# Low token parts on TensorE and ScalarE, second norms on GpSimd, and a later weight maximum in a WKV and mixture-of-experts kernel

**Trace summary.** The page is one execution under the profiler, slowest core; times in us unless marked ns, Lnnn a source line. Parts: engine busy times, 40 slices in busy tenths (PEclk is TensorE's granted clock), DMA queues, the critical chain, the costliest instruction groups (busy, mean ns, idle before and its releaser), DMA issues.

```text
span 760.0 us, 9771 instructions
## 1 busy us (share of the span) xinstructions
PE 700.2 (92%) x3362; PEld 339.8 (45%) x3362; DVE 499.5 (66%) x837; ACT 391.5 (52%) x632; POOL 98.0 (13%) x112
## 2 busy tenths in 40 slices
PE   3466579989999999999999999999999999999998
PEld 2355454434444444444444444444444444444443
DVE  6999966997765665576556655665576556544443
ACT  5679866826546544644365445544454456334430
POOL 2455481201100200020001000010002000000000
PEclk9997669999999999999999999999999999999999
DMA  9300005201100300030002000110011000000112
GB/s 317 129 1 0 1 1 160 90 1 56 55 1 1 111 0 1 2 110 1 1 1 97 14 1 0 65 47 0 0 55 55 0 0 0 1 0 1 56 68 98
DMA packets 17108, 30.44 MB, mean 40 GB/s; under 512 B 800, under 2 KB 2984, under 8 KB 17072
## 3 DMA queue, kind: packets, MB, share of 16 engines
q1 hardware_dynamic: 16896, 29.89, 11.2%
q10 hardware_dynamic: 176, 0.09, 0.0%
HBM read 25.78 MB, written 4.19 MB: 39 GB/s over the span
## 4 chain that ended last, share of the span: by engine, by line
PE 81%; DVE 9%; ACT 3%; issue 3%; DMA 1%; POOL 1%; SPq 0%; DVEq 0%; ACTq 0%; POOLq 0%
PE ps L1552 14%; PE ps L1553 14%; PE ps L1554 14%; PE ps L1578 11%; PE ps L1580 11%; PE ps L1582 11%; DVE arena_t L912 2%; DMA xa<-in_x_dram 1%; DVE arena_t L922 1%; DVE ps L904 1%; PE ps L1493 1%; PE ps L1494 1%; PE ps L1495 1%; DVE arena_y L1110 1%; DVE bn L877 1%
## 5 line engine op out<-in xcount | busy, mean ns | idle before, releaser
L1552 PE MATMUL ps<-arena_y,arena_v 128*128 128x512 f16 x512 | 194.1, 379 | 2.7 <-DVE xa L1241 2.7
L1553 PE MATMUL ps<-arena_y,arena_v 128*128 128x512 f16 x512 | 194.0, 379 | 0.0
L1554 PE MATMUL ps<-arena_y,arena_v 128*128 128x512 f16 x512 | 194.0, 379 | 0.0
L1291 DVE SCALAR_TENSOR_TENSOR arena_v<-arena_t,scale,arena_v 128x512 f16<-128x512 f32 x112 | 86.5, 772 | 118.2 <-ACT arena_v L818 118.2
L1241 DVE SCALAR_TENSOR_TENSOR xa<-ps,rwd,xa 128x512 f32<-128x512 f32 x128 | 95.7, 748 | 66.7 <-PE ps L1554 66.1
L814 ACT ACTIVATE arena_t<-arena_t,bias,gsc 128x512 f32<-128x512 f32 x84 | 68.2, 812 | 100.6 <-DVE arena_t L1327 53.2
L818 ACT ACTIVATE arena_v<-arena_t,scale 128x512 f16<-128x512 f32 x112 | 81.1, 724 | 4.9
L1552 PEld LDWEIGHTS ps<-arena_y,arena_v 128*128 128x128 f16 x512 | 50.1, 98 | 63.9 <-DVE xa L1241 3.1
L1554 PEld LDWEIGHTS ps<-arena_y,arena_v 128*128 128x128 f16 x512 | 50.1, 98 | 60.4
L1553 PEld LDWEIGHTS ps<-arena_y,arena_v 128*128 128x128 f16 x512 | 50.1, 98 | 60.0
L581 POOL TENSOR_TENSOR arena_s<-stage 128x512 f32<-128x512 f32 x7 | 8.9, 1271 | 370.3 <-DMA stage<-in_L_ffn_w_dram 344.9
(11 more groups left out here) (218 smaller groups left out, 1129.8 us busy)
## 6 DMA issues: line engine op xcount, KB each, us to landing
stage<-in_L_ffn_w_dram SPq DMA_DIRECT2D x15, 1024.0 KB, 5.2
arena_v<-in_ctx_dram SPq DMA_DIRECT2D x4, 1024.0 KB, 14.0
out_dram<-xa SPq DMA_DIRECT2D x16, 256.0 KB, 2.0
xa<-in_x_dram SPq DMA_DIRECT2D x3, 1024.0 KB, 12.0
xa<-in_x_dram SPq DMA_DIRECT2D x4, 256.0 KB, 3.4
stage<-in_L_ffn_w_dram SPq DMA_DIRECT2D x4, 256.0 KB, 3.7
b2b<-in_L_ffn_b_dram SPq DMA_DIRECT2D x2, 256.0 KB, 7.0
b1rows<-in_L_ffn_b_dram ACTq DMA_DIRECT2D x1, 64.0 KB
```

The source lines that it names most:

```text
L1291: nc.vector.scalar_tensor_tensor(hl[:, n, f, :], g32[:, slot, :], scale[:, par, HID:HID + 1], hh[:, n, f, :], ALU.mult, ALU.subtract).then ...
L1552: nc.tensor.matmul(psB[t], hid_h, w2h[:, par, f, :], start=(f == 0), stop=False)
L1553: nc.tensor.matmul(psB[t], hid_h, w2l[:, par, f, :], start=False, stop=False)
L1554: last = nc.tensor.matmul(psB[t], hid_l, w2h[:, par, f, :], start=False, stop=(f == FT - 1))
```

**Timings so far.**

| | before |
|---|---|
| time, median of 3 runs | 762.71 us (762.46 to 762.71) |
| time of the profiled execution | 761.74 us |
| its span | 760.0 us |
| TensorE matmul busy | 700.2 us (92%) |
| VectorE busy | 499.5 us (66%) |
| ScalarE busy | 391.5 us (52%) |
| GpSimd busy | 98.0 us (13%) |
| mean granted TensorE clock | 0.973 of full |

**Reference program.**

```python
def _layernorm(x, axis=-1, eps=1e-05):
    m = jnp.mean(x, axis=axis, keepdims=True)
    v = jnp.var(x, axis=axis, keepdims=True)
    return (x - m) / jnp.sqrt(v + eps)
...
        def _wkv(time_decay, time_first, k, v):
            w = -jnp.exp(time_decay)
            u = time_first
...
            def step(carry, kv_t):
                aa, bb, pp = carry
                kt, vt = kv_t
                ww = u + kt
                q = jnp.maximum(pp, ww)
                e1 = jnp.exp(pp - q)
                e2 = jnp.exp(ww - q)
                y_t = (e1 * aa + e2 * vt) / (e1 * bb + e2)
...
    def _L0_ffn_ref(hidden_states, gate_w, w1, b1, w2, b2):
...
        TOP_K = 2
        b, s, d = hidden_states.shape
        x = hidden_states.reshape(-1, d)
        router_logits = x @ gate_w.T
        _, sel = jax.lax.top_k(router_logits.sum(axis=0), TOP_K)
        rw = jax.nn.softmax(router_logits[:, sel].astype(jnp.float32), axis=1)
...
        w1s, b1s = (w1[sel], b1[sel])
        w2s, b2s = (w2[sel], b2[sel])
        h = jax.nn.gelu(jnp.einsum('nd,kdf->knf', x, w1s) + b1s[:, None, :])
        y = jnp.einsum('knf,kfd->knd', h, w2s) + b2s[:, None, :]
        out = jnp.einsum('nk,knd->nd', rw, y)
        return out.reshape(b, s, -1)
    x = x + _L0_xattn_ref(8, 256, 512, L0_xattn_time_decay, L0_xattn_time_first, _layernorm(x, axis=-1), ctx_2048)
    x = x + _L0_ffn_ref(_layernorm(x, axis=-1), L0_ffn_gate_w, L0_ffn_w1, L0_ffn_b1, L0_ffn_w2, L0_ffn_b2)
    return x
```

**Modification.** Four things are changed. For tiles 0 to 5 the low part no longer comes from one VectorE instruction: TensorE subtracts the high part from the turned tile in its bank, with four matmuls by a scaled negative identity, and ScalarE copies what is left out as f16 (tiles 6 to 15 keep VectorE). The second norm of all tiles is GpSimd's, where tiles 0 to 8 were ScalarE's, and the small products for ScalarE's bias go. Of the ten sums that GpSimd formed for token row 0, four stand in the last steps of the routing instead of five, three follow behind it, and three are VectorE's, one behind the maximum of the second weight tile and two ahead of the maximum of the first down weights. In plain, the maximum of the next chunk's w1 stands behind the collection of tile 1 and one token sum stands behind that of tile 0.

```diff
--- before.py
+++ after.py
@@ -122,6 +122,7 @@
         x3l = sb("x3l", [P, CT // 2, GT], F16)
         identh = sb("identh", [P, P], F16)
         nidenth = sb("nidenth", [P, P], F16)
+        nidentx = sb("nidentx", [P, P], F16)
         eps = sb("eps", [P, 1], F32)
         b1T = sb("b1T", [P, E, DFF // P], F32)
         gT = sb("gT", [P, CT, E], F32)
@@ -137,7 +138,6 @@
         ssq = sb("ssq", [P, TILES], F32)
         lnv2 = sb("lnv2", [P, TILES], F32)
         rs2 = sb("rs2", [P, TILES], F32)
-        nmr2 = sb("nmr2", [P, TILES], F32)
         logits = sb("logits", [P, TILES, E], F32)
         tot = sb("tot", [P, E], F32)
         top = sb("top", [P, 8], F32)
@@ -270,12 +270,13 @@
         sq_done = sem("sq_done")
         lnv2_done = sem("lnv2_done")
         rs2_ready = sem("rs2_ready")
-        nmr2_ready = sem("nmr2_ready")
         x2n_pool = sem("x2n_pool")
-        x2n_act = sem("x2n_act")
         x2T_ready = sem("x2T_ready")
         xh_ready = sem("xh_ready")
-        xl_ready = sem("xl_ready")
+        xl_act = sem("xl_act")
+        xl_dve = sem("xl_dve")
+        rest_ready = sem("rest_ready")
+        c_idx = sem("c_idx")
         lg_mm = sem("lg_mm")
         lg_done = sem("lg_done")
 
@@ -339,13 +340,17 @@
 
         assert LAG_TURN_Y >= LAG_RATIO + CT - 1
         STEPS = TILES + LAG_LOGIT
-        ACT_NORMS = TILES - LAG_NORM + 1
+        ACT_LOWS = 6
+
+        def wait_low(eng, count):
+
+            if count > 0:
+                eng.wait_ge(xl_act, min(count, ACT_LOWS))
+            if count > ACT_LOWS:
+                eng.wait_ge(xl_dve, count - ACT_LOWS)
 
         def wait_x2n(eng, t):
-            if t < ACT_NORMS:
-                eng.wait_ge(x2n_act, t + 1)
-            else:
-                eng.wait_ge(x2n_pool, t - ACT_NORMS + 1)
+            eng.wait_ge(x2n_pool, t + 1)
 
         def y_bank(t):
 
@@ -520,11 +525,6 @@
                 nc.gpsimd.tensor_scalar(x2n[:, t % 2, :], xa[:, t, :], nm[:, t:t + 1], rs2[:, t:t + 1],
                                         ALU.add, ALU.mult).then_inc(x2n_pool, 1)
 
-            def second_shift(t):
-                pool.wait_ge(rs2_ready, t + 1)
-                nc.gpsimd.tensor_tensor(nmr2[:, t:t + 1], nm[:, t:t + 1], rs2[:, t:t + 1],
-                                        ALU.mult).then_inc(nmr2_ready, 1)
-
             def first_norm(t):
                 g, j = divmod(t, GB)
                 pool.wait_ge(nmr_ready, g + 1)
@@ -550,7 +550,7 @@
 
                 if n == 0:
                     pool.wait_ge(num_done, TILES)
-                    pool.wait_ge(xl_ready, TILES // 2)
+                    wait_low(pool, TILES // 2)
                 wait(pool, xf_ready, n - (n in (1, 4)))
                 out, plus, minus, op = form_sum(0, n)
                 nc.gpsimd.tensor_tensor(out, plus, minus, op).then_inc(xf_ready, 1)
@@ -558,20 +558,15 @@
             for s in range(STEPS):
                 if at(s, LAG_RATIO) is not None:
                     ratio(at(s, LAG_RATIO))
-                if at(s, LAG_STATES) is not None:
+                if at(s, LAG_STATES) == TILES - 1:
+                    denominator(TILES - 1)
+                if at(s, LAG_NORM) is not None:
+                    second_norm(at(s, LAG_NORM))
+                if at(s, LAG_NORM) is not None and TILES - 6 <= at(s, LAG_NORM) < TILES - 2:
+                    token_form(at(s, LAG_NORM) - (TILES - 6))
+                if at(s, LAG_STATES) is not None and at(s, LAG_STATES) < TILES - 1:
                     denominator(at(s, LAG_STATES))
-                t = at(s, LAG_RESIDUAL)
-                if t is not None and t < ACT_NORMS:
-                    second_shift(t)
-                t = at(s, LAG_NORM)
-                if t is not None and t >= ACT_NORMS:
-                    second_norm(t)
-                if t is not None and TILES - 6 <= t < TILES - 1:
-                    token_form(t - (TILES - 6))
-            for n in range(5, 8):
-                token_form(n)
-            pool.wait_ge(l_ready, TOPK)
-            for n in range(8, 10):
+            for n in range(4, 7):
                 token_form(n)
 
             def weight_forms(c):
@@ -655,11 +650,10 @@
                     nc.scalar.activation(rs2[:, t:t + 1], lnv2[:, t:t + 1], ACT.Exp,
                                          scale=-0.5).then_inc(rs2_ready, 1)
 
-            def second_norm(t):
-                act.wait_ge(nmr2_ready, t + 1)
-                wait(act, x2T_ready, t - 1)
-                nc.scalar.activation(x2n[:, t % 2, :], xa[:, t, :], ACT.Identity,
-                                     scale=rs2[:, t:t + 1], bias=nmr2[:, t:t + 1]).then_inc(x2n_act, 1)
+            def low(t):
+                act.wait_ge(rest_ready, t + 1)
+                nc.scalar.activation(xl[:, :, t * P:(t + 1) * P], psX[t % 2].rearrange("p (k n) -> p k n", k=CT),
+                                     ACT.Copy, scale=X_SCALE).then_inc(xl_act, 1)
 
             def high(t):
                 act.wait_ge(x2T_ready, t + 1)
@@ -679,14 +673,14 @@
             first_rstd(1)
             nc.scalar.activation(identh[:, :], ident[:, :], ACT.Copy).then_inc(c_idh, 1)
             nc.scalar.activation(nidenth[:, :], ident[:, :], ACT.Copy, scale=-1.0).then_inc(c_idh, 1)
+            nc.scalar.activation(nidentx[:, :], ident[:, :], ACT.Copy, scale=-1.0 / X_SCALE).then_inc(c_idx, 1)
             for s in range(STEPS):
                 if at(s, LAG_HIGH) is not None:
                     high(at(s, LAG_HIGH))
                 if at(s, 0) is not None:
                     keys(at(s, 0))
-                t = at(s, LAG_NORM)
-                if t is not None and t < ACT_NORMS:
-                    second_norm(t)
+                if at(s, LAG_LOW) is not None and at(s, LAG_LOW) < ACT_LOWS:
+                    low(at(s, LAG_LOW))
                 g, j = s // GB + 1, s % GB
                 if g < NG:
                     first_norm(g * GB + j)
@@ -937,7 +931,7 @@
                 dve.wait_ge(xh_ready, t + 1)
                 nc.vector.scalar_tensor_tensor(xl[:, :, t * P:(t + 1) * P],
                                                psX[t % 2].rearrange("p (k n) -> p k n", k=CT), X_SCALE,
-                                               xh[:, :, t * P:(t + 1) * P], ALU.mult, ALU.subtract).then_inc(xl_ready, 1)
+                                               xh[:, :, t * P:(t + 1) * P], ALU.mult, ALU.subtract).then_inc(xl_dve, 1)
 
             def logit(t):
                 dve.wait_ge(lg_mm, t + 1)
@@ -1000,7 +994,7 @@
                     terms(u)
                 if n < TILES:
                     aggregate(n)
-                if at(s, LAG_LOW) is not None:
+                if at(s, LAG_LOW) is not None and at(s, LAG_LOW) >= ACT_LOWS:
                     low(at(s, LAG_LOW))
                 if u is not None:
                     states(u)
@@ -1103,11 +1097,12 @@
                 nc.vector.scalar_tensor_tensor(low_out, part, scale[:, par, W1:W1 + 1], high_out,
                                                ALU.mult, ALU.subtract).then_inc(w1l_ready, 1)
 
-            def token_form(n):
-
-                wait(dve, xf2_ready, n - (n in (1, 4)))
-                out, plus, minus, op = form_sum(1, n)
-                nc.vector.tensor_tensor(out, plus, minus, op).then_inc(xf2_ready, 1)
+            def token_form(k, n):
+
+                done = (xf_ready, xf2_ready)[k]
+                wait(dve, done, n - (n in (1, 4)))
+                out, plus, minus, op = form_sum(k, n)
+                nc.vector.tensor_tensor(out, plus, minus, op).then_inc(done, 1)
 
             def low_token_form(unit, n):
 
@@ -1144,6 +1139,8 @@
                 scale_tile(0)
                 for f in range(1, FT):
                     bound_tile(f)
+                    if f == 1:
+                        token_form(0, 7)
                     low_w1(0, 0, f - 1)
                     if f == FT - 1:
                         bound_b1()
@@ -1155,6 +1152,8 @@
                 nc.vector.scalar_tensor_tensor(q[:, 0, HID:HID + 1], mq[:, 0:1], 2.0 * C * CT, mb2[:, 0:1],
                                                ALU.mult, ALU.add).then_inc(q_ready, 1)
                 scales(HID, HID + 1, 0, HID + 1).then_inc(de_ready, 1)
+                for n in range(8, 10):
+                    token_form(0, n)
                 dve.wait_ge(d_w2, 16)
                 nc.vector.tensor_reduce(mx[:, 0, W2:W2 + 1], stage2[:, :, :], AX_XY, ALU.max,
                                         apply_absolute_value=True).then_inc(mx_done, 1)
@@ -1250,12 +1249,13 @@
             def plain():
                 start()
                 begin_down(0, 0, 0)
-                for n in range(6):
-                    token_form(n)
+                for n in range(5):
+                    token_form(1, n)
                 collect(0, 0, 0, 0)
+                token_form(1, 5)
                 up_low(0, 0, 1, 0)
+                collect(0, 0, 0, 1)
                 early_w1(1)
-                collect(0, 0, 0, 1)
```

(20 more changed lines are left out.)

**Effect.** The kernel needs nearly the same time, 0.48% less.

The changed kernel takes 758.74 us (median of 6 runs, 757.64 to 759.80) against 762.46 us before (6 runs, 761.69 to 762.71): 3.7 us less, ratio 0.9952 with a 95% interval of 0.9939 to 0.9964. The profiled execution took 758.49 us with a span of 756.7 us.

What follows compares the result with a forecast made beforehand. The prediction took the fullest engine to pace the routing (ScalarE in steps 8 to 11, VectorE from step 12) and TensorE to be full behind about 114 us; 3.8 us plus 1.9 us gave 5.7 us, so 757.0 us, range 753.5 to 760.8.

Steps and rivals of the forecast that it cites:

- The down projection's term: First chunk: TensorE's 2.66 us wait for tile 1's collection goes, less some 0.7 us for a later wait; net 1.9 us.
- a later wait at the next scales: First chunk: two sums of 0.69 us ahead of the down weights' maximum may bring a wait of some 0.7 us.
- The routing's term of 3.8 us: Routing pipeline, paced by its fullest engine: shorter steps 8 to 15 and one sum less on GpSimd gain 3.8 us.
- steps 8 and 9: Routing: they lose ScalarE's second norm and come down from 5.08 us to VectorE's pace, about 4.44 us; 1.3 us together.
- Steps 10 and 11: Routing, paced by ScalarE: they exchange the norm for a low copy, about 0.2 us each, 0.4 us.
- Steps 12 to 15: Routing: each loses VectorE's 0.59 us low part, 2.4 us, counted as 1.8 us because TensorE gains four matmuls a step.
- a sum that left GpSimd: Between the last norms of the routing: about 1.2 us leaves GpSimd, but ScalarE's statistics follow, so about 0.3 us counts.
- TensorE's clock near 112 us: Granted clock, at half before the change, can move by an altered activity pattern, one or two microseconds either way.

**Why the prediction had the direction and overstated the size.**

The forecast was 757.0 us, 5.7 us less than before; measured were 758.74 us, 3.7 us less (ratio 0.9952, 0.9939 to 0.9964). Its two terms, 3.8 us from the routing and 1.9 us from the first down projection, both came out otherwise, in opposite directions. That the time lies inside the forecast range of 753.5 to 760.8 us is owed in part to luck: the routing gave almost nothing by the search for the experts, and the one wait gave more than its term.

**The main cause of the gain is the moved maximum.** In the kernel before, TensorE waited 2.66 us for the collection of tile 1, behind a maximum of 2.28 us and its two small products. The kernel before with only this maximum moved behind that collection took 759.01 us, ratio 0.9953 (0.9940 to 0.9966), the ratio of the whole change. The changed kernel with only this maximum moved back took 763.15 us, ratio 1.0004 (0.9993 to 1.0016). So the move makes the whole gain or nearly all of it. The rest of the change is not told from nothing by time (758.74 us against 759.01 us with the move alone). In the traces it gives a little: counted from the first scan, the first product of the down projection came at 126.35 and 126.63 us in the changed kernel and in the one with the maximum moved back, and at 127.30 and 127.09 us in the kernel before and in the one with the move alone. That is 0.5 to 0.95 us. From there to the last matmul the changed kernel took 606.87 us and the one before 609.64 us, 2.77 us more.

**The down projection's term was too small.** The forecast subtracted 0.7 us for a later wait at the next scales. From 122 us on TensorE shows one wait, of 0.3 us, for the maximum of the down weights that two token sums now precede, and none after it. Against the 1.9 us forecast, the move alone gave 3.8 us by the medians (762.78 to 759.01 us) and 2.9 us by the traces. The forecast also priced the wait by its length only. In the trace with the maximum back, TensorE's granted clock fell to 0.50 behind the idle 2.5 us (the level of 1.2 GHz), and eight matmuls took 3.25 us instead of 1.73. The trace of the kernel before shows the same idle time and a clock of 1.00 behind it, so this is a cost that an execution can pay or not; how many do, and whether it makes up the difference between 2.9 and 3.8 us, is open. The Trainium skill, in TensorE: Matmul & The Clock Gate, section What's actually happening, says that the clock is either at 1.2 or at 2.4 GHz and depends on how busy the engine has been; the stretches here agree in the two levels, with 0.50 behind the idle time and 1.00 from 160 us on.

**The routing's term of 3.8 us was gone before the experts were searched.** Three things made that up.

1. The steps gained less than forecast, 2.66 us instead of 3.5 us. The forecast let steps 8 and 9 gain 0.65 us each, as ScalarE seemed to pace them at 5.08 us. That step of the forecast failed: they gained nothing. From scan to scan VectorE took 5.18 and 4.47 us there, before and after alike. ScalarE was full, but so was VectorE (busy 5.14 of 5.18 and 4.43 of 4.47 us), and VectorE, which sets the rhythm, did not wait for ScalarE. Steps 10 and 11, where the forecast also took ScalarE for the pace and counted 0.4 us, gained 0.45 and 0.47 us: VectorE, busy all the time there (4.93 of 4.93 and 4.94 of 4.94 us), lost its low part of 0.59 us. Steps 12 to 15 gained 0.73, 0.46, 0.41 and 0.14 us, 1.74 us for 1.8 us forecast. The last 0.3 us of the term, for a sum that left GpSimd, was not tried apart.

2. A queue order gave the gain back, and the forecast did not see it though it stands in the diff: in step 16 GpSimd takes the last denominator ahead of the norm of tile 8, which ScalarE made before. The denominator waits for VectorE's last scan, so the norm came at 92.46 us, TensorE turned the tile at 93.29 us after 4.64 idle us, ScalarE had waited 5.57 us for it, and behind ScalarE's instruction stood the logarithm that the last ratio needs. By that ratio the changed kernel was 0.25 us behind the old one instead of 2.66 us ahead. With the norm put ahead of the denominator the ratio came 2.8 us and the search for the experts 1.85 us sooner.

3. The turning of a tile became a plain f32 matmul, so that the subtraction can be added to its bank. The forecast counted the four added f16 matmuls of tiles 0 to 5 and put the change from transpose to matmul at nothing. It took 1.16 us instead of 0.66 us a tile at full clock and 2.08 us instead of 1.11 at half clock. This holds for all 16 tiles, and in the last steps, behind the last scan, it lies on the chain of each tile. With the transpose back for tiles 6 to 15, which have no subtraction, the last ratio came 1.15 us and the search 1.26 us sooner, and the time was 757.52 us, ratio 0.9938 (0.9926 to 0.9950). The Trainium skill, in the section Terms of the same page, gives trn2 a transpose mode that is four times as fast for FP32; here the ratio was 1.8 at full clock (1.16 to 0.66 us for four blocks), and by these measured times it is nearer two.

With the norm ahead of the denominator and the transpose instruction back for tiles 6 to 15 the changed kernel took 756.21 us, ratio 0.9922 (0.9910 to 0.9934), 6.5 us under the kernel before. So these two took back some 2.5 us by the medians, 2.8 us by the traces. The forecast's sum of 5.7 us was near to that kernel's, but not term by term: steps 8 and 9 still gained nothing there.

**What the forecast left open behind the search.** The forecast allowed one or two microseconds either way for TensorE's clock near 112 us. From the search to the first GELU the changed kernel took 16.1 us and the old one 17.5 us. Two things are seen in the traces: the old one had the token sums of TensorE partly at half clock (0.65 from 112 to 120 us, against 1.00 in the changed one), and GpSimd's last sums no longer run beside VectorE's products for b1, which took 0.64 us instead of 1.49 us. How the 1.4 us divide was not tried. A part of it was used up again. On VectorE the two token sums stand ahead of the maximum of the down weights, which began 113.2 us after the first scan, 0.2 us sooner than before, where the first GELU came 1.5 us sooner; TensorE's first product of the down projection came 0.95 us sooner.

**What to carry to other kernels.**

When a term frees an engine, look at what sets the rhythm from instance to instance (here the scans of VectorE), not only at which engine is full: in steps 8 and 9 two engines were full, and taking 0.72 us of work from ScalarE moved nothing. When an instruction moves to another queue, list what stands ahead of it there and what stands behind its consumer: one norm behind a denominator held up TensorE and ScalarE too, and made the last ratio 2.8 us later. When one long instruction of another engine makes the bounding engine wait, look for another place for it first: moving the 2.28 us maximum by one place was worth nearly as much as the whole change.

**What was not expected of the hardware.**

Four f32 blocks of 128 x 128 turned by plain matmul by the identity are eight rows in the trace and take 1.16 us at a granted clock of 1.00, against four rows and 0.66 us with the transpose instruction. A VectorE product of 128 x 128 f32, twice, took 1.49 us in the two traces in which GpSimd ran a sum beside it and 0.63 to 0.64 us in the five in which it did not. TensorE's clock fell to half behind 2.5 idle us in one trace and stayed full behind 2.7 idle us in another, of a kernel with the same instructions around it.
